# First attention's first pair scored in fp32 from full keys and queries, masks turned by TensorE; idle matmuls in the second and fourth attention

## The chip, the cores and the metric

One Trainium2 chip, 8 cores, each with one batch element of 256 queries and 512 context rows. The metric is the device time of the slowest core in microseconds. Three runs of the kernel before took 356.55, 357.13 and 360.82 us; the median is 357.13 us.

## The reference

Four layers, each a normalised cross-attention and a normalised feed-forward part. The change acts in attention 1 (mask by query and key, biases), and adds idle matmuls in attention 2 (mask by key) and 4 (additive bias). All three have 16 heads of 8 dimensions:

```python
query = _split_heads(q @ Wq + bq)
key_ = _split_heads(k @ Wk + bk)
value = _split_heads(v @ Wv + bv)
scores = jnp.einsum('bhqd,bhkd->bhqk', query, key_) * scale
scores = jnp.where(mask == 0, NEG_INF, scores)
attn = jax.nn.softmax(scores, axis=-1)
ctx = jnp.einsum('bhqk,bhkd->bhqd', attn, value)
...
return ctx @ Wo + bo
...
x = x + _L0_xattn_ref(_layernorm(x, axis=-1), ctx_1024, ctx_1024, mask_Bx1xSxS2_ik1, ...)
```

## The kernel before

Everything of a core's batch element stays in its SBUF; matmuls write eight banks of PSUM. The keys of a narrow attention are split into three bf16 parts, written to DRAM and loaded back as "slots": 96 partitions that hold the parts of one head, with two more for the row's maximum, so that one bf16 matmul gives exact scores less the maximum. "Leading" matmuls score with the first part alone, VectorE takes the row maxima from them with the mask added, GpSimd splits the maxima, TensorE turns them into the slots, and ScalarE copies the slots of a pair of heads and takes the exponentials. In the first attention four pairs of heads are led ahead of the first scores, in the others two. TensorE adds the mask by matmul in the early heads, VectorE adds it in three of four blocks of the later ones. "keep_warm" issues matmuls whose result nobody reads. The feed-forward part follows each attention.

Of the kernel before, what the change touches and what calls it, by code (L numbers as in the profile page):

```python
# [16 lines left out]
P = 128  # L17
# [185 lines left out]
class NarrowKV(Stage):  # L203


    def __init__(self, core, layer, banks, ks_free):
        only = int(layer == 1)
        super().__init__(core, f"kv{layer}", {"k_mm": 1, "v_mm": 1, "k_ev": 1, "ch": 2, "split": 1, "v_cp": 1, "kd_out": 16 * PARTS,
                                              "ks_in": 16 * PARTS, "ks_rest": 16 * PARTS, "km": only, "km_in": 16 * only}, kind="kv")
# [37 lines left out]
    def vector_v(self, dve):  # L247

        c, s = self.core, self.s
        dve.wait_ge(*c.rows_in.at(16))  # L250
        dve.wait_ge(*s["v_mm"].at(1))
        bv = c.rows[:, ROWS["bv"]:ROWS["bv"] + D].rearrange("p (o h d) -> p o h d", o=1, h=HEADS).to_broadcast([P, KC, HEADS, DH])
        dve.tensor_tensor(self.vs[:, :, :, 0:DH], self.banks[1][:, :].rearrange("p (k h d) -> p k h d", k=KC, h=HEADS), bv, ALU.add
                          ).then_inc(s["v_cp"].sem, 1)
# [19 lines left out]
    def sync_out(self, sp):  # L274
        c, s = self.core, self.s
        if self.before is not None:

            sp.wait_ge(*self.before.s["ks_in"].at(16 * PARTS))
            sp.wait_ge(*self.before.s["ks_rest"].at(16 * PARTS))
        for part in range(PARTS):  # L280
# [16 lines left out]
    def sync_rest(self, sp):  # L297

        self.load(sp, slice(1, GROUP), self.s["ks_rest"])
# [9 lines left out]
class NarrowAttention(Stage):  # L309
# [5 lines left out]
    def __init__(self, core, layer, norm, kv, lead=2):  # L315
        self.layer, self.norm, self.kv, self.lead = layer, norm, kv, lead
        self.masked, self.biased = layer == 0, layer == 3
        halves = 2 * HEADS
        super().__init__(core, f"attn{layer}", {
            "q_mm": 1, "q_p0": 2, "qz": GROUP, "ch": 2, "q_split": 1, "s1": HEADS, "maxed": halves, "m_high": HP, "m_ready": HP, "m_tr": HP,  # L320
# [7 lines left out]
    def on_dve(self, i):  # L328

        return self.biased and (i % 2 != 0 or i % 8 == 6) or self.masked and i >= 4 * self.lead and i % 4 != 0  # L330
# [30 lines left out]

    def project_gpsimd(self, pool):
# [7 lines left out]

    def slots(self, pe, b):
# [3 lines left out]
        wait(pe, s["slots_cp"], b)  # L375
        for k in range(2):
            for n in range(PARTS):
                if b == 0 and k == 0:

                    pe.wait_ge(*(s["q_p0"].at(1), s["ch"].at(2), s["q_split"].at(1))[n])  # L380
                pe.matmul(c.ps[7][PART_ROWS * n:PART_ROWS * n + PART_ROWS, k * S:k * S + S], c.pick[:, head_at(2 * b + k), :],  # L381
                          c.qparts[:, n, :], start=True, stop=True, skip_group_check=True)

    def shifts(self, pe, b):
# [3 lines left out]
        for k in range(2):  # L388
            for q in range(QC):
                at = k * S + q * P  # L390
                ins = pe.matmul(c.ps[7][SHIFT_ROW:SHIFT_ROW + SHIFT_PARTS, at:at + P], c.mparts[:, q, 2 * b + k, :], c.identb[:, :],  # L391
# [3 lines left out]
    def gpsimd(self, pool):  # L395

        c, s = self.core, self.s
        for b in range(HP):
            pool.wait_ge(*s["maxed"].at(4 * b + 4))
            m, parts = c.mx[:, :, 2 * b:2 * b + 2], c.mparts[:, :, 2 * b:2 * b + 2, :]  # L400
            high = parts[:, :, :, 0:1].rearrange("p q n o -> p q (n o)")
# [17 lines left out]
    def scores(self, pe, n, hf):  # L419
# [3 lines left out]
        if i >= 2 and self.on_dve(i - 2):  # L423
# [39 lines left out]

    def before_scores(self, pe):
# [22 lines left out]
    def tensor(self, pe, project_values=None):  # L487
# [3 lines left out]
        keep_warm(c, pe, c.ps[0], 3)  # L491
        self.leading(pe, 0)
        self.leading(pe, 1)
        if project_values is not None:
            project_values(pe)
        pe.wait_ge(*c.picks.at(PART_SLOTS))
        self.slots(pe, 0)
        pe.wait_ge(*s["q_p0"].at(2))
        keep_warm(c, pe, c.ps[6], 2)
        self.leading(pe, 2)  # L500
        keep_warm(c, pe, c.ps[6], 3)
        self.shifts(pe, 0)
        self.leading(pe, 3)
        for u in range(4, 2 * lead):
            keep_warm(c, pe, c.ps[6], 3)
            self.leading(pe, u)
        self.before_scores(pe)
        self.pair_scores(pe, 0)
        self.slots(pe, 1)
        for b in range(HP):  # L510
# [3 lines left out]
            self.values_at(pe, b, 0)  # L514
            if b == HP - 2:
# [9 lines left out]
            self.values_at(pe, b, 1)  # L525
            if b + 2 < HP:
# [27 lines left out]
    def scalar(self, act):  # L554
        c, s = self.core, self.s

        def slots_out(b):
            act.wait_ge(*s["m_tr"].at(b + 1))
            act.activation(c.qs[0:MASK_ROW, 2 * b:2 * b + 2, :], c.ps[7][0:MASK_ROW, :].rearrange("p (h q) -> p h q", h=2),  # L559
# [23 lines left out]
        slots_out(0)  # L583
        for b in range(HP):
# [8 lines left out]
        values_out(GROUPS - 1)  # L593
        for q in range(QC):
            act.wait_ge(*s["a_tr"].at(q + 1))
            act.activation(c.attT[:, q * P:q * P + P], c.ps[(6, 2)[q]][:, 0:P], ACT.Copy).then_inc(s["a_cp"].sem, 1)

    def vector_max(self, dve, values_in=None):
# [11 lines left out]
        def unit(u):  # L610
            dve.wait_ge(*s["s1"].at(u + 1))
            b, q = divmod(u, QC)
            for k in range(2):
                n = 2 * b + k
                if self.masked and u < QC:
                    dve.wait_ge(*c.mrow_done.at(u + 1))
# [927 lines left out]
def build(nc, dram, out):  # L1544
    core = Core()
    with ExitStack() as ctx:
# [55 lines left out]
        for of in (c.attn_w, c.kparts, c.vs):  # L1602
# [43 lines left out]
        c.mask_in, c.mcol_in = m["mask_in"], m["mcol_in"]  # L1646
# [13 lines left out]
        kv0 = NarrowKV(c, 0, (c.ps[7], c.ps[5]), None)  # L1660
        at0 = NarrowAttention(c, 0, n0, kv0, lead=4)
# [365 lines left out]
```

## Time and profile before

| what | value |
|---|---|
| median of 3 runs (lowest, highest) | 357.13 us (356.55, 360.82) |
| profiled execution, own time | 359.75 us |
| its span, slowest core (4) | 357.7 us |
| PE / PEld / DVE / ACT / POOL busy | 92% / 55% / 59% / 48% / 23% |
| chain that ended last | PE 65%, DVE 12%, issue 9%, ACT 5%, DMA 4%, POOL 4% |
| core 4, chain: key parts to DRAM | 10.05 us, takes 4.77 us |
| core 4, chain: slots back from DRAM | 16.11 us, takes 6.08 us |
| last value matmuls of attention 1, core 0 (chain) | 50.57 us, 1.96 us |

The span of a profile runs from the first to the last instruction of one core, and is shorter than the time of that execution. PE is TensorE's matmuls, PEld its weight loads, DVE VectorE, ACT ScalarE, POOL GpSimd. The granted clock of TensorE is 1.00 at full speed (2.4 GHz) and 0.50 at the lower level (1.2 GHz). These lines of the page show it in 40 slices of 8.9 us on core 4:

```profile
PE   6889989999989999899998899999889989999885
...
PEclk9989999999985799999999999999999999899999
```

### The profile page before, as it was taken

The page shows a single profiled execution, that of the slowest core. Times are in us where ns is not written, and L with a number is a line of the kernel's source. Part 1 is how long each engine was busy: PE and PEld are TensorE (multiplying, and loading weights), DVE is VectorE, ACT ScalarE, POOL GpSimd, SP SyncE. Part 2 cuts the span into 40 slices and gives each one's busy share as a digit, 9 for nine tenths or more (in the row PEclk, how much of TensorE's full clock was granted, in tenths as well). Part 3 has the DMA queues.
Part 4 walks back from the last instruction along what each step waited for, and adds up shares of the span by engine and source line. Part 5 has one row for each costly group of instructions (what it writes and reads, how often), then busy time and mean ns, then how long its engine had stood idle before and what let it go on. Part 6 is the DMA issues. An engine that isn't in the chain of part 4 may idle for free.

```text
span 357.7 us, 6408 instructions; the slowest of 8 cores (348.8 to 357.7 us)
## 1 busy us (share of the span) xinstructions
PE 329.0 (92%) x2386; PEld 196.2 (55%) x2386; DVE 212.5 (59%) x583; ACT 170.6 (48%) x350; POOL 81.4 (23%) x141
## 2 busy tenths in 40 slices
PE   6889989999989999899998899999889989999885
PEld 3335434334733444798994455565579934455363
DVE  4977663835457583464453778858431259796553
ACT  3127873573146685334343554543354325566351
POOL 3301120019120010030001087674173021000000
PEclk9989999999985799999999999999999999899999
DMA  7699983002897005200009300000600000000000
GB/s 166 170 187 334 302 268 82 3 0 57 187 241 208 2 5 143 62 1 2 0 9 325 137 2 2 0 2 0 214 3 2 1 0 2 2 0 3 0 2 15
DMA packets 10690, 28.08 MB, mean 78 GB/s; under 512 B 1627, under 2 KB 5284, under 8 KB 10276
## 3 DMA queue, kind: packets, MB, share of 16 engines
q1 hardware_dynamic: 10228, 26.83, 27.1%
q10 hardware_dynamic: 432, 0.85, 0.8%
q8 instruction: 19, 0.31, 0.4%
q14 instruction: 11, 0.09, 0.1%
HBM read 26.18 MB, written 1.44 MB: 77 GB/s over the span
## 4 chain that ended last, share of the span: by engine, by line
PE 65%; DVE 12%; issue 9%; ACT 5%; DMA 4%; POOL 4%; SPq 0%; POOLq 0%; DVEq 0%; ACTq 0%
PE ps L857 10%; PE ps L872 8%; PE ps L433 5%; PE ps L451 4%; PE ps L1210 4%; PE ps L1227 3%; PE ps L432 3%; PE ps L416 3%; PE ps L114 2%; PE ps L1108 2%; PE ps L1104 2%; DVE sc L629 2%; DMA ks<-k_slots 2%; PE ps L381 2%; PE ps L391 2%
## 5 line engine op out<-in xcount | busy, mean ns | idle before, releaser
L619 DVE CUSTOM_DVE_ANT_0 junk<-ps,masks 128x512 bf16<-128x512 f32 x64 | 41.3, 687 | 15.4 <-PE ps L416 15.0
L576 ACT ACTIVATE pbuf<-ps 128x512 f32<-128x512 f32 x64 | 35.6, 594 | 20.6 <-PE ps L433 20.4
L857 PE MATMUL ps<-xn,weights_a 128*128 128x256 f32 x192 | 44.5, 381 | 0.8 <-ACT xn L199 0.5
L114 PE MATMUL ps<-identb 128*128 128x512 bf16 (+1 forms) x147 | 39.3, 391 | 2.5 <-DVE ps L1918 2.5
L433 PE MATMUL ps<-qs,ks 98*128 98x256 bf16 (+1 forms) x192 | 38.4, 298 | 0.7 <-ACT pbuf L576 0.4
L857 PEld LDWEIGHTS ps<-xn,weights_a 128*128 128x128 f32 x192 | 35.3, 191 | 5.3 <-ACT xn L199 0.6
L451 PE MATMUL ps<-pbuf,vs 128*9 128x256 f32 x384 | 29.2, 396 | 1.9 <-ACT pbuf L576 1.3
L891 ACT ACTIVATE pbuf<-ps,cols 128x256 f32<-128x256 f32 x32 | 15.1, 474 | 25.3 <-PE ps L857 23.9
L1362 DVE TENSOR_REDUCE mx<-ps 128x1 f32<-128x512 f32 x32 | 20.6, 685 | 10.5 <-PE ps L1178 10.4
L1318 ACT ACTIVATE pbuf<-ps 128x512 f32<-128x512 f32 x32 | 17.4, 595 | 16.8 <-PE ps L1210 16.8
L1350 POOL TENSOR_TENSOR sc<-pbuf 128x512 f32<-128x512 f32 x15 | 19.1, 1270 | 24.2 <-ACT pbuf L1318 23.2
L907 DVE SCALAR_TENSOR_TENSOR xs<-ps,gate_we,xs 128x128 f32<-128x128 f32 x32 | 10.0, 348 | 24.1 <-PE ps L872 23.8
L576 ACT ACTIVATE pbuf<-sc 128x512 f32<-128x512 f32 x32 | 19.9, 630 | 8.9 <-DVE sc L629 8.8
L917 DVE SCALAR_TENSOR_TENSOR pbuf<-ps,cols,pbuf 128x256 f32<-128x256 f32 x32 | 15.2, 483 | 13.5 <-ACT pbuf L891 13.5
L433 PEld LDWEIGHTS ps<-qs,ks 98*128 98x128 bf16 (+1 forms) x192 | 17.6, 103 | 10.0 <-issue 3.3
L559 ACT ACTIVATE qs<-ps 98x512 bf16<-98x512 f32 x24 | 14.2, 592 | 18.3 <-PE ps L391 18.3
L114 PEld LDWEIGHTS ps<-identb 128*128 128x128 bf16 x147 | 13.8, 103 | 16.5 <-issue 5.7
L402 POOL CAST mparts<-mx 128x4 bf16<-128x4 f32 x24 | 5.0, 209 | 78.3 <-DVE mx L619 78.3
L416 PE MATMUL ps<-kparts,xn 32*128 32x512 bf16 x96 | 20.1, 425 | 2.4 <-DVE xn L355 1.7
L619 DVE CUSTOM_DVE_ANT_0 junk<-ps,wide 128x512 bf16<-128x512 f32 x32 | 20.6, 685 | 0.7 <-PE ps L416 0.6
L895 ACT ACTIVATE pbuf<-ps,cols 128x256 f32<-128x256 f32 x32 | 14.2, 474 | 12.6 <-PE ps L857 12.6
L181 POOL TENSOR_TENSOR norm_st<-norm_st,half 128x2 f32<-128x2 f32 x8 | 5.7, 707 | 55.0 <-DVE norm_st L171 55.0
(247 smaller groups left out, 573.6 us busy)
## 6 DMA issues: line engine op xcount, KB each, us to landing
weights_a<-in_ffn_w SPq DMA_DIRECT2D x8, 512.0 KB, 11.7
weights_a<-in_ffn_w SPq DMA_DIRECT2D x2, 2048.0 KB, 13.3
ks<-k_slots SPq DMA_DIRECT2D x9, 384.0 KB, 7.0
wide<-in_wide_w SPq DMA_DIRECT2D x1, 2048.0 KB, 23.6
weights_b<-in_ffn_w SPq DMA_DIRECT2D x4, 512.0 KB, 26.4
weights_a<-in_ffn_w1a SPq DMA_DIRECT2D x4, 512.0 KB, 9.5
weights_a<-in_ffn_w1b SPq DMA_DIRECT2D x4, 512.0 KB, 11.2
k_slots<-kparts SPq DMA_DIRECT2D x9, 128.0 KB, 2.3
```

Source lines behind the costliest of these rows:

```text
L114: pe.matmul(bank[:, 0:columns], core.identb[:, :], over(core.identb[:, :], columns // P), start=True, stop=True)
L416: ins = pe.matmul(c.ps[2 * (u % 2) + k][:, :], c.qz[r, i, q * P:q * P + P], self.k16[r, :], start=True, stop=True)
L433: ins = pe.matmul(o, c.ks[0:R, h, kc * P:kc * P + P], c.qs[0:R, n, :], start=not extra, stop=True)
L451: ins = pe.matmul(self.value_bank(g)[32 * i:32 * i + DH + 1, 0:S], c.vs[self.layer][:, kc, head_at(GROUP * g + i), :], c.pT[g % 2][:, i, k ...
L576: act.activation(c.pT[g % 2][:, n % GROUP, 2 * hf:2 * hf + 2, :], scores, ACT.Exp).then_inc(s["exped"].sem, 1)
L619: dve.tensor_tensor_reduce(c.junk[:, k, :], c.ps[2 * (u % 2) + k][:, :], other[q], 1.0, -3.4e38, ALU.add, ALU.max, c.mx[:, q, n:n + 1]).th ...
L857: ins = pe.matmul(c.ps[i % 4][:, g * S:g * S + S], w[:, e, f * P:f * P + P], c.xnT[:, :], start=True, stop=True)
L872: ins = pe.matmul(self.out(e - 1, t), self.h[(e - 1) % 2][:, f, t * P:t * P + P], self.w2[:, e - 1, f, :], start=(f == 0), stop=(f == FC - 1))
L917: dve.scalar_tensor_tensor(out=self.h[e % 2][:, f, :], in0=c.ps[i % 4][:, S:2 * S], scalar=self.column(1, e, f), in1=self.act_a[i % 2][:, ...
L1318: act.activation(self.pT[p % 2][:, k, 2 * hf:2 * hf + 2, :], self.scored[k][:, :].rearrange("p (k q) -> p k q", k=2), ACT.Exp).then_inc(s[ ...
L1350: pool.tensor_tensor(c.half_sum[:, :, :], pT[:, h % 2, 0:2, :], pT[:, h % 2, 2:4, :], ALU.add).then_inc(s["halved"].sem, 1)
L1362: dve.tensor_reduce(c.mx[:, q, h:h + 1], self.leads[k][:, :], AX.X, ALU.max).then_inc(s["maxed"].sem, 1)
```

## The change

The key and query of the first pair of heads in the first attention are kept whole, in fp32, and scored without slots; their maxima are turned into rows of the same partitions and subtracted by a matmul. The mask by columns is no longer loaded but turned from the mask by rows by TensorE and copied by ScalarE; GpSimd makes the second half of the mask by rows. The value bias is added after the weighted sum, per column. Three pairs (0 to 2) are led ahead of pair 1's scores, where four were led ahead of pair 0's. VectorE adds the mask in every second block from the third head on. The loads of the rows and of the second attention's weights are issued behind those of the slots, and the slots come in three loads, not two. In the second and fourth attention two idle matmuls are issued at each half of the first two steps (in the first attention at the second half of its first step).

```diff
@@ -244,14 +246,11 @@
         act.activation(self.vs[:, :, :, 0:DH], self.banks[1][:, :].rearrange("p (k h d) -> p k h d", k=KC, h=HEADS),
                        ACT.Copy).then_inc(s["v_cp"].sem, 1)
 
-    def vector_v(self, dve):
-
-        c, s = self.core, self.s
-        dve.wait_ge(*c.rows_in.at(16))
-        dve.wait_ge(*s["v_mm"].at(1))
-        bv = c.rows[:, ROWS["bv"]:ROWS["bv"] + D].rearrange("p (o h d) -> p o h d", o=1, h=HEADS).to_broadcast([P, KC, HEADS, DH])
-        dve.tensor_tensor(self.vs[:, :, :, 0:DH], self.banks[1][:, :].rearrange("p (k h d) -> p k h d", k=KC, h=HEADS), bv, ALU.add
-                          ).then_inc(s["v_cp"].sem, 1)
+    def scalar_full(self, act):
+
+        c, s = self.core, self.s
+        act.wait_ge(*s["ch"].at(1))
+        act.activation(c.k_direct, self.banks[0][:, :], ACT.Identity, bias=c.bqk[:, 1:2]).then_inc(s["k_full"].sem, 1)
 
     def gpsimd_mask(self, pool):
...
@@ -296,7 +297,11 @@
 
     def sync_rest(self, sp):
 
-        self.load(sp, slice(1, GROUP), self.s["ks_rest"])
+        if self.layer == 0:
+            self.load(sp, slice(1, 2), self.s["ks_rest"])
+            self.load(sp, slice(2, GROUP), self.s["ks_last"])
+        else:
+            self.load(sp, slice(1, GROUP), self.s["ks_rest"])
 
     def load(self, sp, heads, signal):
...
         self.masked, self.biased = layer == 0, layer == 3
+
+        self.direct = int(layer == 0)
         halves = 2 * HEADS
         super().__init__(core, f"attn{layer}", {
-            "q_mm": 1, "q_p0": 2, "qz": GROUP, "ch": 2, "q_split": 1, "s1": HEADS, "maxed": halves, "m_high": HP, "m_ready": HP, "m_tr": HP,
+            "q_mm": 1, "q_p0": 2, "qz": GROUP, "q_direct": int(layer == 0), "ch": 2, "q_split": 1, "s1": HEADS, "maxed": halves, "m_high": HP, "m_ready": HP, "m_tr": HP,
             "slots_cp": HP, "s2": halves, "biased": self.dve_blocks(halves), "exped": halves, "pv": GROUPS, "u_cp": GROUPS, "u_tr": GROUPS,
...
 
-        return self.biased and (i % 2 != 0 or i % 8 == 6) or self.masked and i >= 4 * self.lead and i % 4 != 0
+        return self.biased and (i % 2 != 0 or i % 8 == 6) or self.masked and i >= 4 * self.direct and (i % 4 != 0 if i >= 4 * (HP - self.lead) else i % 2 != 0)
 
     def dve_blocks(self, i):
...
+    def direct_queries(self, act):
+
+        c, s = self.core, self.s
+        act.wait_ge(*c.own_done.at(1))
+        act.wait_ge(*s["q_p0"].at(2))
+        act.activation(c.q_direct, c.qfull[:, :], ACT.Copy, scale=c.own[:, 0:1]).then_inc(s["q_direct"].sem, 1)
+
     def project_gpsimd(self, pool):
 
...
+    def slot_bank(self, b):
+
+        return self.core.ps[5 if self.direct and b == self.direct else 7]
+
     def slots(self, pe, b):
 
         c, s = self.core, self.s
 
-        wait(pe, s["slots_cp"], b)
+        if b != self.direct or b == 0:
+            wait(pe, s["slots_cp"], b)
         for k in range(2):
             for n in range(PARTS):
-                if b == 0 and k == 0:
+                if b == self.direct and k == 0:
 
                     pe.wait_ge(*(s["q_p0"].at(1), s["ch"].at(2), s["q_split"].at(1))[n])
-                pe.matmul(c.ps[7][PART_ROWS * n:PART_ROWS * n + PART_ROWS, k * S:k * S + S], c.pick[:, head_at(2 * b + k), :],
+                pe.matmul(self.slot_bank(b)[PART_ROWS * n:PART_ROWS * n + PART_ROWS, k * S:k * S + S], c.pick[:, head_at(2 * b + k), :],
                           c.qparts[:, n, :], start=True, stop=True, skip_group_check=True)
 
...
+            if b < self.direct:
+                parts = c.m_wide[:, :, 2 * b:2 * b + 2, 0:SHIFT_PARTS]
+            if b == 0 and self.direct:
+                pool.wait_ge(*c.direct_made.at(3))
...
@@ -420,7 +443,10 @@
 
         c, s = self.core, self.s
         i, h, bank, R = 2 * n + hf, head_at(n), c.ps[4 + hf], self.rows
-        if i >= 2 and self.on_dve(i - 2):
+        if 2 * self.direct <= n < 2 * self.direct + 1 and self.direct:
+
+            pe.wait_ge(*s["exped"].at(i - 2))
+        elif i >= 2 and self.on_dve(i - 2):
             wait(pe, s["biased"], self.dve_blocks(i - 1))
         else:
...
 
+    def direct_bank(self, hf, k):
+
+        return self.core.ps[4 + 2 * hf + k]
+
+    def direct_scores(self, pe, b, hf):
+
+        c, s = self.core, self.s
+        if b == 0 and hf == 0:
+            pe.wait_ge(*c.mcol_done.at(2))
+            pe.wait_ge(*self.kv.s["k_full"].at(1))
+            pe.wait_ge(*s["q_direct"].at(1))
+        for k in range(2):
+            pe.matmul(self.direct_bank(hf, k)[:, :], c.identb[:, :], c.mcol[:, 2 * hf:2 * hf + 2, :], start=True, stop=False, skip_group_check=True)
+        for kk in range(2):
+            kc = 2 * hf + kk
+            for k in range(2):
+                j = 2 * b + k
+                r = slice(PART_ROWS * j, PART_ROWS * j + PART_ROWS)
+                pe.matmul(self.direct_bank(hf, k)[:, kk * S:kk * S + S], c.k_direct[r, kc * P:kc * P + P], c.q_direct[r, :],
+                          start=False, stop=False, skip_group_check=True)
+
+    def direct_shift(self, pe, b, hf):
+
+        c, s = self.core, self.s
+        if hf == 0:
+            pe.wait_ge(*s["slots_cp"].at(b + 1))
+        for k in range(2):
+            j = 2 * b + k
+            r = slice(PART_ROWS * j, PART_ROWS * j + PART_ROWS)
+            pe.matmul(self.direct_bank(hf, k)[:, :], c.minus[r, :], over(c.rows_direct[r, :], 2), start=False, stop=True,
+                      skip_group_check=True).then_inc(s["s2"].sem, 1)
+
+    def turn_bank(self, b):
+
+        return self.core.ps[6]
+
+    def direct_turn(self, pe, b):
+
+        c, s = self.core, self.s
+        if b == 0:
+            pe.wait_ge(*c.direct_made.at(3))
+        pe.wait_ge(*s["m_ready"].at(b + 1))
+        for k in range(2):
+            j = 2 * b + k
+            r = slice(PART_ROWS * j, PART_ROWS * j + PART_ROWS)
+            for q in range(QC):
+                ins = pe.matmul(self.turn_bank(b)[r, q * P:q * P + P], c.m_wide[:, q, j, :], c.identb[:, :], start=True, stop=True,
+                                skip_group_check=True)
+        ins.then_inc(s["m_tr"].sem, 1)
+
+    def turn_mask(self, pe):
+
+        c = self.core
+        pe.wait_ge(*c.mrow_done.at(1))
+        pe.wait_ge(*c.mrow_second.at(1))
+        for kc in range(KC):
+            for q in range(QC):
+                at = kc % 2 * S + q * P
+                ins = pe.matmul(c.ps[4 + kc // 2][:, at:at + P], c.mrow[:, q, kc * P:kc * P + P], c.identb[:, :], start=True, stop=True,
+                                skip_group_check=True)
+            if kc % 2 == 1:
+                ins.then_inc(c.mcol_turned.sem, 1)
+
     def before_scores(self, pe):
 
...
         pe.wait_ge(*s["slots_cp"].at(b + 1))
+        if 2 * b == 2 * GROUP and self.layer == 0:
+            pe.wait_ge(*self.kv.s["ks_last"].at(16 * PARTS))
...
@@ -488,30 +579,17 @@
         c, s, lead = self.core, self.s, self.lead
         for signal in self.bank_waits:
             pe.wait_ge(*signal)
-        keep_warm(c, pe, c.ps[0], 3)
-        self.leading(pe, 0)
-        self.leading(pe, 1)
-        if project_values is not None:
-            project_values(pe)
-        pe.wait_ge(*c.picks.at(PART_SLOTS))
-        self.slots(pe, 0)
-        pe.wait_ge(*s["q_p0"].at(2))
-        keep_warm(c, pe, c.ps[6], 2)
-        self.leading(pe, 2)
-        keep_warm(c, pe, c.ps[6], 3)
-        self.shifts(pe, 0)
-        self.leading(pe, 3)
-        for u in range(4, 2 * lead):
-            keep_warm(c, pe, c.ps[6], 3)
-            self.leading(pe, u)
-        self.before_scores(pe)
-        self.pair_scores(pe, 0)
-        self.slots(pe, 1)
-        for b in range(HP):
+        if self.direct:
+            self.tensor_direct(pe, project_values)
+        else:
+            self.tensor_open(pe)
+        for b in range(self.direct, HP):
             more = b + lead < HP
             if more:
                 self.leading(pe, 2 * (b + lead))
             self.values_at(pe, b, 0)
+            if b < 2 - self.direct:
+                keep_warm(c, pe, c.ps[6], 2)
             if b == HP - 2:
                 pe.wait_ge(*s["maxed"].at(2 * HEADS))
                 self.turn_back(pe, 0)
@@ -523,6 +601,8 @@
             if more:
                 self.leading(pe, 2 * (b + lead) + 1)
             self.values_at(pe, b, 1)
+            if b < 2:
+                keep_warm(c, pe, c.ps[6], 2)
             if b + 2 < HP:
                 self.slots(pe, b + 2)
             if b + 1 < HP:
@@ -539,6 +619,54 @@
             pe.wait_ge(*s["a_cp"].at(q + 1))
             pe.matmul(c.ps[4 + q][:, 0:D], c.attT[:, q * P:q * P + P], c.attn_w[self.layer][:, 3, :], start=True, stop=True).then_inc(s["wo"].sem, 1)
 
+    def tensor_direct(self, pe, project_values):
+
+        c, s = self.core, self.s
+        keep_warm(c, pe, c.ps[0], 3)
+        self.leading(pe, 0)
+        self.leading(pe, 1)
+        self.turn_mask(pe)
+        pe.wait_ge(*s["q_p0"].at(2))
+        project_values(pe)
+        self.leading(pe, 2)
+        self.direct_scores(pe, 0, 0)
+        self.leading(pe, 3)
+        pe.wait_ge(*self.kv.s["v_cp"].at(1))
+        self.direct_turn(pe, 0)
+        keep_warm(c, pe, c.ps[7], 1)
+        self.direct_shift(pe, 0, 0)
+        self.leading(pe, 4)
+        self.direct_scores(pe, 0, 1)
+        self.direct_shift(pe, 0, 1)
+        pe.wait_ge(*c.picks.at(PART_SLOTS))
+        pe.wait_ge(*s["exped"].at(2))
+        self.slots(pe, 1)
+        self.shifts(pe, 1)
+        self.leading(pe, 5)
+        pe.wait_ge(*s["exped"].at(4))
+        keep_warm(c, pe, c.ps[7], 2)
+        self.before_scores(pe)
+        self.pair_scores(pe, 1)
+        self.slots(pe, 2)
+
+    def tensor_open(self, pe):
+
+        c, s = self.core, self.s
+        keep_warm(c, pe, c.ps[0], 3)
+        self.leading(pe, 0)
+        self.leading(pe, 1)
+        pe.wait_ge(*c.picks.at(PART_SLOTS))
+        self.slots(pe, 0)
+        pe.wait_ge(*s["q_p0"].at(2))
+        keep_warm(c, pe, c.ps[6], 2)
+        self.leading(pe, 2)
+        keep_warm(c, pe, c.ps[6], 3)
+        self.shifts(pe, 0)
+        self.leading(pe, 3)
+        self.before_scores(pe)
+        self.pair_scores(pe, 0)
+        self.slots(pe, 1)
+
     def turned(self, g, q):
 
         bank = self.core.ps[3][:, q * S:q * S + S] if g >= GROUPS // 2 else self.core.ps[q][:, 0:S]
@@ -556,7 +684,7 @@
 
         def slots_out(b):
             act.wait_ge(*s["m_tr"].at(b + 1))
-            act.activation(c.qs[0:MASK_ROW, 2 * b:2 * b + 2, :], c.ps[7][0:MASK_ROW, :].rearrange("p (h q) -> p h q", h=2),
+            act.activation(c.qs[0:MASK_ROW, 2 * b:2 * b + 2, :], self.slot_bank(b)[0:MASK_ROW, :].rearrange("p (h q) -> p h q", h=2),
                            ACT.Copy).then_inc(s["slots_cp"].sem, 1)
...
@@ -580,8 +708,25 @@
             act.activation(c.uT[g][:, :], self.value_bank(g)[:, 0:S], ACT.Copy).then_inc(s["u_cp"].sem, 1)
         if self.layer == 1:
             act.wait_ge(*c.ones_row.at(1))
-        slots_out(0)
-        for b in range(HP):
+
+        def rows_out(b):
+            act.wait_ge(*s["m_tr"].at(b + 1))
+            r = slice(2 * PART_ROWS * b, 2 * PART_ROWS * b + 2 * PART_ROWS)
+            act.activation(c.rows_direct[r, :], self.turn_bank(b)[r, 0:S], ACT.Copy).then_inc(s["slots_cp"].sem, 1)
+
+        def direct_exponentials(b, hf):
+            for k in range(2):
+                act.wait_ge(*s["s2"].at(4 * b + 2 * hf + k + 1))
+                act.activation(c.pT[0][:, 2 * b + k, 2 * hf:2 * hf + 2, :], self.direct_bank(hf, k)[:, :].rearrange("p (k q) -> p k q", k=2),
+                               ACT.Exp).then_inc(s["exped"].sem, 1)
+        if self.direct:
+            rows_out(0)
+            direct_exponentials(0, 0)
+            slots_out(1)
+            direct_exponentials(0, 1)
+        else:
+            slots_out(0)
+        for b in range(self.direct, HP):
             exponentials(2 * b)
             if b + 1 < HP:
...
         act.wait_ge(*s["u_cp"].at(GROUPS - 1))
         values_out(GROUPS - 1)
+        if self.layer == 0:
+            act.wait_ge(*c.bv_in.at(16))
         for q in range(QC):
             act.wait_ge(*s["a_tr"].at(q + 1))
-            act.activation(c.attT[:, q * P:q * P + P], c.ps[(6, 2)[q]][:, 0:P], ACT.Copy).then_inc(s["a_cp"].sem, 1)
-
-    def vector_max(self, dve, values_in=None):
+            to, of = c.attT[:, q * P:q * P + P], c.ps[(6, 2)[q]][:, 0:P]
+            if self.layer == 0:
+
+                act.activation(to, of, ACT.Identity, bias=c.bv).then_inc(s["a_cp"].sem, 1)
+            else:
+                act.activation(to, of, ACT.Copy).then_inc(s["a_cp"].sem, 1)
+
+    def vector_max(self, dve):
         c, s, lead = self.core, self.s, self.lead
         if self.masked:
...
@@ -613,7 +765,7 @@
             for k in range(2):
                 n = 2 * b + k
                 if self.masked and u < QC:
-                    dve.wait_ge(*c.mrow_done.at(u + 1))
+                    dve.wait_ge(*(c.mrow_done, c.mrow_second)[u].at(1))
 
                 wait(dve, s["maxed"], 2 * u + k - 1)
                 dve.tensor_tensor_reduce(c.junk[:, k, :], c.ps[2 * (u % 2) + k][:, :], other[q], 1.0, -3.4e38, ALU.add, ALU.max,
...
-        if self.masked:
-            self.mask_rows(dve, 0)
-        unit(0)
-        if self.masked:
-            self.mask_rows(dve, 1)
-        unit(1)
-        unit(2)
-        unit(3)
-        early = 2 if lead == 2 else GROUP
-        for i in range(1, early):
-            self.head_rows(dve, i).then_inc(s["qz"].sem, 1)
-        if self.masked:
-            self.mask_columns(dve)
-            values_in(dve)
-        for u in range(4, 2 * lead):
+        early = GROUP if self.direct else 2
+        for u in range(2 * lead):
             unit(u)
-        for b in range(HP):
+            if u == 1 and self.direct:
+                self.head_rows(dve, 1).then_inc(s["qz"].sem, 1)
+        if not self.direct:
+            self.head_rows(dve, 1).then_inc(s["qz"].sem, 1)
+        for u in range(2 * lead, 2 * (self.direct + lead)):
+            unit(u)
+            if u == 2 * lead + 1:
+                for i in range(2, early):
+                    self.head_rows(dve, i).then_inc(s["qz"].sem, 1)
+        for b in range(self.direct, HP):
             if self.on_dve(4 * b):
                 add_bias(4 * b)
...
@@ -661,17 +809,18 @@
                 for i in range(early, GROUP):
                     self.head_rows(dve, i).then_inc(s["qz"].sem, 1)
 
-    def mask_rows(self, dve, q):
+    def mask_rows(self, eng, q, signal):
         c = self.core
-        dve.wait_ge(*c.mask_in.at(16))
-        dve.tensor_scalar(c.mrow[:, q, :], c.mraw[:, q, :], 0.0, -BIG, ALU.is_equal, ALU.mult).then_inc(c.mrow_done.sem, 1)
-
-    def mask_columns(self, dve):
+        eng.wait_ge(*c.mask_in.at(16))
+        eng.tensor_scalar(c.mrow[:, q, :], c.mraw[:, q, :], 0.0, -BIG, ALU.is_equal, ALU.mult).then_inc(signal.sem, 1)
+
+    def mask_columns(self, act):
+
         c = self.core
-        dve.wait_ge(*c.mcol_in.at(16))
         for half in range(2):
-            kc = slice(2 * half, 2 * half + 2)
-            dve.tensor_scalar(c.mcol[:, kc, :], c.mcolraw[:, kc, :], 0.0, -BIG, ALU.is_equal, ALU.mult).then_inc(c.mcol_done.sem, 1)
+            act.wait_ge(*c.mcol_turned.at(half + 1))
+            act.activation(c.mcol[:, 2 * half:2 * half + 2, :], c.ps[4 + half][:, :].rearrange("p (k q) -> p k q", k=2), ACT.Copy
+                           ).then_inc(c.mcol_done.sem, 1)
 
     def vector_out(self, dve):
...
@@ -1657,10 +1811,10 @@
 
         B23, B45 = c.ps[2:4], c.ps[4:6]
         n0 = Norm(c, "norm0", B45)
-        kv0 = NarrowKV(c, 0, (c.ps[7], c.ps[5]), None)
-        at0 = NarrowAttention(c, 0, n0, kv0, lead=4)
+        kv0 = NarrowKV(c, 0, (c.ps[7], c.ps[6]), None)
+        at0 = NarrowAttention(c, 0, n0, kv0)
         kv1 = NarrowKV(c, 1, c.ps[6:8], at0.s2_done)
-        at0.bank_waits, at0.late_waits = [kv0.s["ch"].at(1)], [kv0.s["v_cp"].at(1)]
+        at0.bank_waits, at0.late_waits = [], [kv0.s["ch"].at(1)]
...
@@ -1694,12 +1848,12 @@
                 sp.dma_start(c.ks[SHIFT_ROW:MASK_ROW, :, :], c.junk[0:SHIFT_PARTS, 1:2, :].to_broadcast([SHIFT_PARTS, HEADS, S2])
                              ).then_inc(c.shift_rows.sem, 16)
                 sp.dma_start(c.attn_w[0][:, 2:4, :], dram["attn_w0"][:, 2:4, :]).then_inc(c.attn_vo_in.sem, 16)
-                sp.dma_start(c.rows[:, :], dram["rows"].to_broadcast([P, NROWS])).then_inc(c.rows_in.sem, 16)
-                load(c.mcolraw, "mask_cols", m["mcol_in"])
                 kv0.sync_out(sp)
-                load(c.attn_w[1][:, :, :], "attn_w1", c.attn_w_in[1])
                 kv0.sync_in(sp)
                 kv0.sync_rest(sp)
+                sp.dma_start(c.rows[:, 0:ROWS["bv"]], dram["rows"][:, 0:ROWS["bv"]].to_broadcast([P, ROWS["bv"]])).then_inc(c.rows_in.sem, 16)
+                sp.dma_start(c.bv, dram["rows"][:, ROWS["bv"]:ROWS["bv"] + D].rearrange("o (p c) -> p (o c)", c=1)).then_inc(c.bv_in.sem, 16)
+                load(c.attn_w[1][:, :, :], "attn_w1", c.attn_w_in[1])
                 load(c.gw[:, :, :], "gate_w", c.gw_in)
                 for layer in (1, 2):
...
@@ -1769,6 +1923,7 @@
                 for layer in (0, 1):
                     pool.memset(c.vs[layer][:, :, :, DH:DH + 1], 1.0).then_inc(c.vs_ones.sem, 1)
                 n0.gpsimd(pool)
+                at0.mask_rows(pool, 1, c.mrow_second)
                 at0.project_gpsimd(pool)
                 at0.gpsimd(pool)
...
@@ -1882,7 +2037,11 @@
                 kv0.scalar(act)
                 n0.scalar(act)
                 at0.project_scalar(act)
+                kv0.scalar_full(act)
+                at0.direct_queries(act)
+                at0.mask_columns(act)
                 act.wait_ge(*c.vs_ones.at(2))
+                kv0.scalar_v(act)
                 at0.scalar(act)
                 kv1.scalar(act)
...
@@ -1921,12 +2080,18 @@
                 dve.wait_ge(*c.made.at(1))
                 dve.tensor_reduce(c.own[:, :], c.ident[:, :].rearrange("p (g i d) -> p i g d", i=GROUP, d=DH), AX.XY, ALU.add
                                   ).then_inc(c.own_done.sem, 1)
+                dve.memset(c.wide_zeros, 0.0).then_inc(c.direct_made.sem, 1)
+                dve.wait_ge(*c.direct_made.at(1))
+                for j in range(GROUP):
+                    ins = dve.memset(c.minus[PART_ROWS * j:PART_ROWS * j + SHIFT_PARTS, :], -1.0)
+                ins.then_inc(c.direct_made.sem, 2)
                 n0.vector(dve)
                 kv0.vector(dve)
                 at0.project_vector(dve)
+                at0.mask_rows(dve, 0, c.mrow_done)
                 dve.wait_ge(*c.kd_zeros.at(16))
                 dve.wait_ge(*c.shift_rows.at(16))
-                at0.vector_max(dve, kv0.vector_v)
+                at0.vector_max(dve)
                 dve.wait_ge(*c.cols_in.at(16))
                 at0.vector_out(dve)
                 n1.vector(dve)
```

## Rows read from the trace of the kernel before

**Rows 1.** Timeline of TensorE on core 0: start us, us, engine, line, operation, count

```profile
20.48 0.82 PE L114 MATMUL ps<-identb 128*128 128x512 bf16 x3
...
21.70 0.28 PE L432 MATMUL ps<-masks,identb 128*128 128x256 bf16 x1
...
25.31 0.28 PE L432 MATMUL ps<-masks,identb 128*128 128x256 bf16 x1
```

**Rows 2.** Busy time by stretch of core 4, then core 6, with clock and DMA

```profile
108.00:112.00 4.00, 4.00 (x28) 1.50 (x22) 2.41 (x8) 2.09 (x5) 0.27 (x2) 0.50 0.99 195
...
108.00:112.00 4.00, 3.43 (x31) 1.36 (x29) 3.82 (x14) 3.42 (x7) 0.40 (x2) 1.00 0.82 315
```

**Rows 3.** Span and mean granted clock of each core

```profile
core 0: 349.1 us, clock 1.000
...
core 4: 357.7 us, clock 0.965
...
core 6: 351.2 us, clock 1.000
```

More of the change, by code:

```diff
@@ L208, in __init__ @@
         super().__init__(core, f"kv{layer}", {"k_mm": 1, "v_mm": 1, "k_ev": 1, "ch": 2, "split": 1, "v_cp": 1, "kd_out": 16 * PARTS,
-                                              "ks_in": 16 * PARTS, "ks_rest": 16 * PARTS, "km": only, "km_in": 16 * only}, kind="kv")
+                                              "ks_in": 16 * PARTS, "ks_rest": 16 * PARTS, "km": only, "km_in": 16 * only,
+                                              "k_full": int(layer == 0), "ks_last": 16 * PARTS * (layer == 0)}, kind="kv")
         self.layer, self.banks, self.ks_free = layer, banks, ks_free
@@ L279, in sync_out @@
             sp.wait_ge(*self.before.s["ks_rest"].at(16 * PARTS))
+            if self.before.layer == 0:
+                sp.wait_ge(*self.before.s["ks_last"].at(16 * PARTS))
         for part in range(PARTS):
@@ L309, with __init__ @@
 class NarrowAttention(Stage):
-    def __init__(self, core, layer, norm, kv, lead=2):
-        self.layer, self.norm, self.kv, self.lead = layer, norm, kv, lead
+    def __init__(self, core, layer, norm, kv):
+        self.layer, self.norm, self.kv, self.lead = layer, norm, kv, 2
         self.masked, self.biased = layer == 0, layer == 3
+        self.direct = int(layer == 0)
         halves = 2 * HEADS
         super().__init__(core, f"attn{layer}", {
-            "q_mm": 1, "q_p0": 2, "qz": GROUP, "ch": 2, "q_split": 1, "s1": HEADS, "maxed": halves, "m_high": HP, "m_ready": HP, "m_tr": HP,
+            "q_mm": 1, "q_p0": 2, "qz": GROUP, "q_direct": int(layer == 0), "ch": 2, "q_split": 1, "s1": HEADS, "maxed": halves, "m_high": HP, "m_ready": HP, "m_tr": HP,
             "slots_cp": HP, "s2": halves, "biased": self.dve_blocks(halves), "exped": halves, "pv": GROUPS, "u_cp": GROUPS, "u_tr": GROUPS,
@@ L390, in shifts @@
                 at = k * S + q * P
-                ins = pe.matmul(c.ps[7][SHIFT_ROW:SHIFT_ROW + SHIFT_PARTS, at:at + P], c.mparts[:, q, 2 * b + k, :], c.identb[:, :],
+                ins = pe.matmul(self.slot_bank(b)[SHIFT_ROW:SHIFT_ROW + SHIFT_PARTS, at:at + P], c.mparts[:, q, 2 * b + k, :], c.identb[:, :],
                                 start=True, stop=True, skip_group_check=True)
@@ L1635, in build @@
         c.mraw = c.pbuf[:, 0:1024].bitcast(I32).rearrange("p (q k) -> p q k", q=QC)
-        c.mcolraw = c.pbuf[:, 1024:2048].bitcast(I32).rearrange("p (k q) -> p k q", k=KC)
-        misc = {n: Sig(sem(n)) for n in ["x_in", "ctx_in", "cols_in", "rows_in", "made", "iotas", "ones_made", "mask_in", "mcol_in", "kmask_in", "gw_in", "wide_in",
-                                         "cidx_in", "adapt_in", "frow_in", "fcol_in", "own", "shift_rows", "mrow_done", "mcol_done", "attn_vo_in",
+        c.k_direct, c.q_direct = c.pbuf[:, 5120:5632], c.pbuf[:, 5632:5888]
+        c.rows_direct, c.minus = c.pbuf[:, 5888:6016].bitcast(BF16), c.pbuf[:, 6016:6080].bitcast(BF16)
+        c.wide_zeros = c.pbuf[:, 6016:6208]
+        c.m_wide = c.pbuf[:, 6080:6208].bitcast(BF16).rearrange("p (q n r) -> p q n r", q=QC, n=4)
+        c.bv = c.rows[:, ROWS["bv"]:ROWS["bv"] + 1]
+        misc = {n: Sig(sem(n)) for n in ["x_in", "ctx_in", "cols_in", "rows_in", "made", "iotas", "ones_made", "mask_in", "kmask_in", "gw_in", "wide_in",
+                                         "bv_in", "mcol_turned", "mrow_second", "direct_made", "cidx_in", "adapt_in", "frow_in", "fcol_in", "own", "shift_rows", "mrow_done", "mcol_done", "attn_vo_in",
                                          "fcol_ch", "fcol_done", "bqk_mm", "bqk_done", "w_turned", "cleared", "vs_ones", "ones_row", "zero", "kd_zeros", "picks", "wdec_zero", "stored", "euler_made"]}
@@ L1645, in build @@
         c.euler_made = m["euler_made"]
-        c.mask_in, c.mcol_in = m["mask_in"], m["mcol_in"]
+        c.mask_in, c.bv_in, c.mcol_turned, c.direct_made, c.mrow_second = (m[n] for n in (
+            "mask_in", "bv_in", "mcol_turned", "direct_made", "mrow_second"))
         c.mrow_done, c.mcol_done, c.fcol_done = m["mrow_done"], m["mcol_done"], m["fcol_done"]
```

## The prediction

> Two things bound the kernel where the change acts. In the first attention TensorE may not score a pair until the key slots have gone to DRAM and back; on core 0 idle matmuls and leading scores fill the time, pair 0 starts at 21.70 us and pair 1 at 25.31 us [rows 1]. From there TensorE, then the chain of VectorE add and ScalarE exponential, pace the stage. In the second attention core 4 runs at half the granted clock while core 6, with the same code, runs at full clock [rows 2], and core 4 sets the kernel's time: 357.7 us against 351.2 us [rows 3].
>
> The change scores pair 0 in the slot wait, from full keys, so that pair 1 comes first behind it: 25.31 - 21.70 = 3.6 us leave the path. The masks by column, rows and second weights move behind the slot loads, which should bring the slots in some 2 us earlier, and VectorE has only 12 maxima to do before, not 16. Against this, one pair of leading scores and four maxima (0.69 us each in the page) move into the loop, VectorE gets four more adds, and two idle matmuls are added. I count 4 us gained.
>
> The idle matmuls in the second and fourth attention cost 8 x 0.21 us each if none is hidden (three take 0.82 us with the pipeline's end [rows 1]). On core 6, 0.57 us of 4 was idle in that stretch [rows 2], so about half is hidden: 1.5 us lost in both. What they may return is the low clock of core 4, up to 357.7 - 351.2 = 6.5 us [rows 3].
>
> So core 6 goes from 351.2 to about 348.7 us. If one core of eight still loses clock in one stage, the kernel ends near 353; I take half of that chance, and expect 350.
>
> The strongest way to the other side: the first attention's opening now depends on a longer ScalarE chain (full keys, queries, turned masks, values, four exponentials) and has fewer idle matmuls, so that TensorE falls to the low clock there on the slowest core, and the second attention's loss of clock stays: nothing gained, 6 us lost there, 362 us.
>
> I predict 350 us, 344 to 356; faster by over 2% 0.47, within 2% 0.46, slower 0.07.

## The result and the profile after

The changed kernel took 353.06 us (median of 4 runs, 351.95 to 358.08) against 358.98 us of the kernel before, measured beside it. The ratio of the undisturbed executions is 0.9888, 95% interval 0.9845 to 0.9932: 1.1% or 4.0 us faster. The medians lie 5.9 us apart. In the slowest execution after, 358.08 us, core 3 had a mean clock of 0.970 and took 356.4 us. The ratio leaves out that execution and the one of 363.79 us before, and every time of an experiment below leaves out those in which two or more cores of a die were held at a lower clock for over 100 us, which any of these kernels can meet.

Cores of the profiled execution after (its own time 353.83 us), to be read against [rows 3]:

```profile
core 0: 350.6 us, clock 0.985
core 1: 347.9 us, clock 1.000
core 2: 347.9 us, clock 0.995
core 3: 348.4 us, clock 0.995
core 4: 346.6 us, clock 0.999
core 5: 352.1 us, clock 0.985
core 6: 346.9 us, clock 1.000
core 7: 346.7 us, clock 1.000
```

The four cores that lost no clock are at 346.6 to 347.9 us, and cores 2 and 3, at 0.995, at 347.9 and 348.4 us. Cores 0 and 5, at a mean clock of 0.985, are 4 to 5 us longer, and core 5 sets the time. The page of core 5, in 40 slices of 8.8 us, shows where:

```profile
PEclk9976999999999999999999999999999999999999
```

The clock is now low in the third and fourth slice, the first attention; before, on core 4, it was low in the twelfth to fourteenth, the second attention, and a little in the third. To see what each stage costs, take the start of the transposes that open each normalisation (timeline of TensorE, start us, us). Core 6 before:

```profile
9.71 0.63 PE L189 MATMUL ps<-ident,xn 128*128 128x128 f32 x2
...
60.10 0.59 PE L189 MATMUL ps<-ident,xn 128*128 128x128 f32 x2
...
98.55 0.59 PE L189 MATMUL ps<-ident,xn 128*128 128x128 f32 x2
...
138.89 0.59 PE L189 MATMUL ps<-ident,xn 128*128 128x128 f32 x2 [0.70 <-DVE xn L175]
```

Core 6 after:

```profile
8.94 0.38 PE L189 MATMUL ps<-ident,xn 128*128 128x128 f32 x2
...
54.22 0.58 PE L189 MATMUL ps<-ident,xn 128*128 128x128 f32 x2
...
92.67 0.58 PE L189 MATMUL ps<-ident,xn 128*128 128x128 f32 x2
...
133.91 0.58 PE L189 MATMUL ps<-ident,xn 128*128 128x128 f32 x2 [0.69 <-DVE xn L175]
```

Core 5 after:

```profile
8.93 0.38 PE L189 MATMUL ps<-ident,xn 128*128 128x128 f32 x2
...
59.41 0.58 PE L189 MATMUL ps<-ident,xn 128*128 128x128 f32 x2
```

From these and the same rows of the other cores:

| stretch | before, full clock | after, full clock | with low clock |
|---|---|---|---|
| first to second normalisation (attention 1) | 49.8 to 50.9 us | 45.3 to 45.8 us | before 52.2 and 52.3 (cores 4, 5); after 47.6 to 50.5 (cores 3, 0, 5) |
| third to fourth (attention 2) | 40.33 | 41.25 | before 45.69 (core 4) |
| seventh to eighth (attention 4) | 49.17 | 49.88 | before 50.44 (core 4); after 51.04 (core 2) |

The full-clock columns hold every core that lost no clock in the stretch. What happens at the low clock's start is seen on core 5 after, TensorE's timeline; in brackets the idle time before an instruction and what ended it:

```profile
18.97 0.38 PE L519 MATMUL ps<-pbuf 32*128 32x512 bf16 x2
19.28 0.29 PE L400 MATMUL ps<-qparts,pick 128*32 128x256 bf16 x3
...
19.61 0.39 PE L439 MATMUL ps<-kparts,xn 32*128 32x512 bf16 x2
21.38 0.60 PE L114 MATMUL ps<-identb 128*128 128x512 bf16 x2 [1.38 <-ACT pbuf L720]
21.82 0.31 PE L458 MATMUL ps<-masks,identb 128*128 128x256 bf16 x1
```

Busy time by stretch on the same core (PE, PEld, DVE, ACT, POOL, then clock, DMA share, GB/s):

```profile
20.00:22.00 2.00, 0.62 (x5) 0.37 (x5) 1.71 (x6) 1.33 (x3) 0.40 (x2) 0.98 0.99 123
22.00:24.00 2.00, 2.00 (x14) 0.77 (x12) 0.69 (x1) 0.64 (x2) 0.00 (x0) 0.50 1.00 165
24.00:30.00 6.00, 6.00 (x30) 2.24 (x28) 3.55 (x10) 3.01 (x5) 0.40 (x2) 0.50 1.01 236
```

TensorE has scored pair 0 and stands idle for 1.38 us until ScalarE has taken pair 0's last exponentials (L720). Two idle matmuls (L114) come behind that wait. Right after it the clock is 0.50, for 10.2 us. Core 6 has the same instructions and the same wait and stays at full clock, with its first score of pair 1 (L458) at 21.05 us:

```profile
20.61 0.60 PE L114 MATMUL ps<-identb 128*128 128x512 bf16 x2 [1.38 <-ACT pbuf L720]
21.05 0.27 PE L458 MATMUL ps<-masks,identb 128*128 128x256 bf16 x1
```

The data do not ask for the whole of that wait. Pair 0's scores lie in banks 4 to 7, and pair 1's first scores go to banks 4 and 5. ScalarE on core 6 after:

```profile
18.99 0.60 ACT L687 ACTIVATE qs<-ps 98x512 bf16<-98x512 f32 x1 [1.32 <-PE ps L410]
19.48 1.08 ACT L720 ACTIVATE pbuf<-ps 128x512 f32<-128x512 f32 x2
```

The exponentials at 19.48 us are the third and fourth and read banks 6 and 7. Banks 4 and 5 were read before, and pair 1's part of the slots (L687) was copied by 19.59 us. The key slots that pair 1 needs had landed too: their three loads were issued at 13.5 to 14.8 us and took at most 4.7 us. The code waits for the fourth exponential ahead of the two idle matmuls, which write bank 7. Without that wait pair 1 could have been scored from about 19.6 us, an estimate from these rows, and not from 21.05 us; no run moved the wait.

### The profile page after: what moved, and what is told of

The parts are those of the page before. It is cut to its first block, busy times and chain, and to the rows that moved or that the text cites. A ratio compares the mean times of both kernels' runs of the same rounds, so it can differ in the third digit from the quotient of the medians.

```text
span 352.1 us, 6445 instructions; the slowest of 8 cores (346.6 to 352.1 us)
## 1 busy us (share of the span) xinstructions
PE 325.2 (92%) x2392; PEld 194.7 (55%) x2392; DVE 214.0 (61%) x588; ACT 173.8 (49%) x355; POOL 83.3 (24%) x142
## 4 chain that ended last, share of the span: by engine, by line
PE 71%; DVE 11%; issue 9%; ACT 4%; POOL 4%; POOLq 0%; DVEq 0%; ACTq 0%
PE ps L1006 10%; PE ps L1021 8%; PE ps L459 5%; PE ps L114 5%; PE ps L477 4%; PE ps L1359 4%; PE ps L1376 3%; PE ps L439 3%; PE ps L458 3%; PE ps L1257 2%; PE ps L1253 2%; PE ps L410 2%; PE ps L1354 2%; PE ps L400 2%; POOL norm_st L181 1%
## 5 line engine op out<-in xcount | busy, mean ns | idle before, releaser
L114 PE MATMUL ps<-identb 128*128 128x512 bf16 (+1 forms) x151 | 41.3, 392 | 3.9 <-DVE ps L2077 2.5
L704 ACT ACTIVATE pbuf<-ps 128x512 f32<-128x512 f32 x56 | 31.6, 595 | 12.4 <-PE ps L459 12.1
L459 PE MATMUL ps<-qs,ks 98*128 98x256 bf16 (+1 forms) x184 | 33.5, 284 | 0.9 <-ACT qs L687 0.5
L477 PE MATMUL ps<-pbuf,vs 128*9 128x256 f32 x384 | 28.3, 386 | 1.5 <-ACT pbuf L704 1.3
L704 ACT ACTIVATE pbuf<-sc 128x512 f32<-128x512 f32 x36 | 22.5, 631 | 11.9 <-DVE sc L781 11.8
L1467 ACT ACTIVATE pbuf<-ps 128x512 f32<-128x512 f32 x32 | 17.4, 596 | 16.8 <-PE ps L1359 16.8
L114 PEld LDWEIGHTS ps<-identb 128*128 128x128 bf16 x151 | 14.0, 103 | 19.1 <-issue 7.0
L1066 DVE SCALAR_TENSOR_TENSOR pbuf<-ps,cols,pbuf 128x256 f32<-128x256 f32 x32 | 15.2, 482 | 13.6 <-ACT pbuf L1040 13.5
L459 PEld LDWEIGHTS ps<-qs,ks 98*128 98x128 bf16 (+1 forms) x184 | 16.4, 101 | 8.5 <-issue 2.1
L439 PE MATMUL ps<-kparts,xn 32*128 32x512 bf16 x96 | 18.8, 397 | 1.8 <-DVE xn L362 1.8
L687 ACT ACTIVATE qs<-ps 98x512 bf16<-98x512 f32 x23 | 13.6, 591 | 11.1 <-PE ps L410 10.9
```

What stands on the lines that cost most here:

```text
L114: pe.matmul(bank[:, 0:columns], core.identb[:, :], over(core.identb[:, :], columns // P), start=True, stop=True)
L439: ins = pe.matmul(c.ps[2 * (u % 2) + k][:, :], c.qz[r, i, q * P:q * P + P], self.k16[r, :], start=True, stop=True)
L459: ins = pe.matmul(o, c.ks[0:R, h, kc * P:kc * P + P], c.qs[0:R, n, :], start=not extra, stop=True)
L477: ins = pe.matmul(self.value_bank(g)[32 * i:32 * i + DH + 1, 0:S], c.vs[self.layer][:, kc, head_at(GROUP * g + i), :], c.pT[g % 2][:, i, k ...
L704: act.activation(c.pT[g % 2][:, n % GROUP, 2 * hf:2 * hf + 2, :], scores, ACT.Exp).then_inc(s["exped"].sem, 1)
L1066: dve.scalar_tensor_tensor(out=self.h[e % 2][:, f, :], in0=c.ps[i % 4][:, S:2 * S], scalar=self.column(1, e, f), in1=self.act_a[i % 2][:, ...
```

## The experiments

Two theories concern the idle matmuls in attention 2 and 4 (A: they hold the clock there; B: they do not), three the loss in attention 1 (C: the idle stretch; D: the small matmuls before it; E: only the amount of work).

**Without the idle matmuls in attention 2 and 4.**

```diff
-            if b < 2 - self.direct:
-                keep_warm(c, pe, c.ps[6], 2)
...
-            if b < 2:
+            if b < 2 and self.direct:
                 keep_warm(c, pe, c.ps[6], 2)
```

> The change without its idle matmuls in the second and fourth attention; all else of it stays. Full-clock stretches from the second and fourth normalisation should return to 40.3 us and 49.2 us (from 41.25 and 49.9), 1.6 us less on an undisturbed core. Theory A (the idle matmuls are what keeps TensorE at full clock in attention 2): a core falls to the low clock there again in some executions and loses up to 5 us, so the slowest core stays at 353 us or goes to 356. Rival B (the low clock in attention 2 was no matter of these matmuls): no core loses clock there, and the kernel takes 353.1 - 1.6 = 351.4 us, ratio to the kernel before 0.984.

Measured: 353.19 and 355.01 us, against 358.64 us of the kernel before on the same chip. On seven cores the stretches went back to 40.3 and 49.2 us, so the idle matmuls cost 0.9 and 0.7 us. Six of the eight profiled cores lost 3.4 to 10.2 us of full clock in attention 1, whose code is that of the change. Core 2 fell to the low clock in attention 2 for 17 us (45.7 us). In the execution of 353.19 us the slowest core had a mean clock of 0.985, as with the loss in attention 1. The time lies where theory A had it, but one core is no proof; the next run is the test.

**Only the idle matmuls, on the kernel before.**

```diff
             self.values_at(pe, b, 0)
+            if b < 2 and self.layer != 0:
+                keep_warm(c, pe, c.ps[6], 2)
...
             self.values_at(pe, b, 1)
+            if b < 2 and self.layer != 0:
+                keep_warm(c, pe, c.ps[6], 2)
```

> The kernel before, with only the idle matmuls in the second and fourth attention added (eight in each). Undisturbed cores: 1.6 us longer, 350.7 to 353 us. Theory A: no core loses clock in attention 2, the slowest core is one with the short loss in attention 1 (2 us) at about 354 us, kernel time 355.5, ratio 0.99. Rival B: a core still loses clock in attention 2, 359 us + 1.6 = 360.6 us, ratio 1.005.

Measured: 360.84 us, as rival B had it, against 358.64 us. Two cores, 2 and 5, ran 20 us of attention 2 at the low clock and took 49.33 us for it, 8.1 us more than the other six; core 4 of the kernel before had taken 45.69 us, 5.4 us more than the others. Core 5 of this kernel, TensorE's timeline:

```profile
101.70 0.39 PE L416 MATMUL ps<-kparts,xn 32*128 32x512 bf16 x2
102.03 1.46 PE L114 MATMUL ps<-identb 128*128 128x512 bf16 x3
103.42 0.58 PE L391 MATMUL ps<-identb,mparts 128*2 128x128 bf16 x4
...
106.87 1.04 PE L114 MATMUL ps<-identb 128*128 128x512 bf16 x2
```

At 102.03 three idle matmuls of the old kernel take 1.46 us instead of 0.8: the clock falls there. The first pair that this part of the change adds is issued at 106.87 us, 4.8 us behind the fall. It cannot prevent it, and as long as the clock is low each pair costs 1.04 us. Theory A falls. All five profiled falls in attention 2, in any of these kernels, lie at the same place, 5.5 to 5.7 us behind the start of the third normalisation's transposes; at full clock the first added pair comes 9.0 us behind them.

The opening of attention 1 is the old one here, and core 3 lost 10.2 us of full clock in it (55.4 us for the stretch), behind a wait for the slots; core 1 waited longer and lost none (core 3, then core 1):

```profile
22.81 0.37 PE L432 MATMUL ps<-masks,identb 128*128 128x256 bf16 x1 [1.09 <-DMA ks<-k_slots]
...
23.20 0.27 PE L432 MATMUL ps<-masks,identb 128*128 128x256 bf16 x1 [1.41 <-DMA ks<-k_slots]
```

**The idle stretch filled.** Six idle matmuls stand ahead of the wait in place of two behind it. Bank 4 is free there; bank 7 is still read.

```diff
         self.leading(pe, 5)
+        keep_warm(c, pe, c.ps[4], 6)
         pe.wait_ge(*s["exped"].at(4))
-        keep_warm(c, pe, c.ps[7], 2)
```

> The change, with its two idle matmuls behind the wait for pair 0's exponentials replaced by six ahead of that wait, where TensorE stood idle for 1.38 us. An undisturbed core loses none of them on the path: 0.3 to 0.4 us less in attention 1. Theory C (TensorE falls to the low clock at 20 us because of this idle stretch): no core shows the 10 us at low clock, the slowest core has 347.5 us, and the kernel takes 349 us, ratio 0.973. Rival D (it is the pair's scoring before, small matmuls on 32 rows and in fp32, that loses the clock): some core loses it in each run as in the change, and the kernel takes 352.7 us, ratio 0.988.

Measured: every execution was one of those left out, so its time says nothing (median 369.75 us). But none of its eight profiled cores lost clock in attention 1, and all took 44.8 to 45.5 us for it. Two of them, 0 and 5, lost 6.8 and 3.4 us of full clock in attention 4 (52.54 and 51.04 us).

**The change again, for comparison.** Same file as the change.

> The change itself again, on the same chip as the next two, for comparison. From four executions: in each, one to three of the eight cores lose 4 to 5 us at the low clock near 20 us (mean clock about 0.985), the others take 346 to 349 us. Expected here: the same, 353 us, ratio to the kernel before 0.989; stage from the first to the second normalisation 45.3 us at full clock and 47.6 to 50.5 us with the loss.

Measured: 353.36 and 354.73 us; the kernel before on the same chip 358.79 to 362.10 us. In the profile six of eight cores lost 3 to 10 us of full clock in attention 1, with 46.9 to 50.5 us for the stretch. Core 1 by stretch, idle from 18.57 to 19.95 us:

```profile
18.00:20.00 2.00, 0.62 (x13) 0.21 (x6) 1.38 (x5) 1.57 (x3) 0.01 (x1) 0.91 0.86 182
20.00:22.00 2.00, 2.00 (x8) 0.99 (x8) 0.32 (x2) 0.12 (x1) 0.39 (x2) 0.50 0.99 202
```

Here the clock fell inside the idle stretch, at about 19.6 us. In the fifteen falls of attention 1 with this opening (the change twice, and once without its later idle matmuls: 24 profiled cores) the clock fell 1.0 to 2.2 us behind the start of the stretch.

**The idle stretch filled, again.** Same edit as above.

> The same kernel as the one with six idle matmuls ahead of the wait for pair 0's exponentials, a second time. Theory C (the idle stretch loses the clock): again no core loses clock between the first and second normalisation, whose stretch is 44.8 to 45.5 us on every core; the kernel takes 349 us where nothing else loses clock. Rival D (the small matmuls before it): cores at a mean clock of 0.985 come back, and the slowest core takes 351 us.

Measured: 349.87 us, 3.5 to 4.9 us less than the change beside it, with all cores between 345.8 and 348.1 us at a clock of 0.999 or 1.000. In the profile none of eight cores lost clock in attention 1 (44.8 to 45.6 us). Core 1, timeline and stretches:

```profile
17.95 0.39 PE L439 MATMUL ps<-kparts,xn 32*128 32x512 bf16 x2
18.27 1.47 PE L114 MATMUL ps<-identb 128*128 128x512 bf16 x6
19.71 0.28 PE L458 MATMUL ps<-masks,identb 128*128 128x256 bf16 x1
```

```profile
18.00:20.00 2.00, 2.00 (x15) 0.81 (x12) 1.62 (x6) 1.57 (x3) 0.19 (x1) 1.00 0.99 237
20.00:22.00 2.00, 2.00 (x22) 1.15 (x21) 1.49 (x5) 1.28 (x3) 0.21 (x1) 1.00 0.93 192
```

TensorE's busy time from 18 to 20 us went from 0.62 to 2.00 us, and the clock of the two slices from 0.91 and 0.50 to 1.00. Rival D falls: the small matmuls are all still there.

**The same six idle matmuls, 3 us earlier.**

```diff
         self.direct_shift(pe, 0, 0)
+        keep_warm(c, pe, c.ps[7], 6)
         self.leading(pe, 4)
```

> The change with six more idle matmuls put right behind the first half of pair 0's scores, some 3 us earlier, and the wait for the exponentials left as it is: as much more work for TensorE as in the kernel with the stretch filled, but the idle stretch of about 1.4 us stays. The second half of pair 0's scores comes 1.3 us later, so an undisturbed core takes 46.5 us from the first to the second normalisation, 1.3 us more than the change. Theory C (it is the idle stretch itself): cores still lose 2 to 5 us at the low clock there, kernel time 354.5 us. Rival E (only the amount of work in the opening counts, wherever it lies): no core loses clock there, kernel time 350.5 us.

Measured: 354.21 us, where theory C had 354.5 and rival E 350.5. Two of eight profiled cores lost clock in attention 1. Core 0, timeline and stretches:

```profile
19.87 0.39 PE L439 MATMUL ps<-kparts,xn 32*128 32x512 bf16 x2
21.64 0.60 PE L114 MATMUL ps<-identb 128*128 128x512 bf16 x2 [1.38 <-ACT pbuf L721]
```

```profile
20.00:22.00 2.00, 0.62 (x4) 0.14 (x3) 1.70 (x6) 1.57 (x3) 0.24 (x2) 1.00 0.96 171
22.00:24.00 2.00, 2.00 (x16) 0.94 (x14) 0.63 (x2) 0.60 (x1) 0.16 (x1) 0.58 1.05 162
```

The stretch of 1.38 us is still there and the clock falls behind it. Two profiled cores in place of six is fewer, but the mean clocks of all executions on this chip bear theory C out. Of the cores with a mean clock above 0.95, 23 of 32 stood at 0.995 or below with the change, 3 of 32 with the stretch filled, and 20 of 36 here. A mean clock does not tell the stage; these kernels differ only in the first attention. So rival E falls: what counts is where the six matmuls stand. Core 4 of this run also fell in attention 2, for 20 us, with the idle matmuls in place (49.36 us).

## Why the prediction was too low

The forecast was 350 us (344 to 356), a gain of 2%. The change was faster, and 353.06 us lies in the range, but the gain was 1.1%.

The main cause of the measured outcome: an undisturbed core became 3 to 4 us shorter (4.6 to 5.1 us won in the first attention, 1.6 us spent on idle matmuls), and the slowest core then lost 4 to 5 us to a low clock that the change itself makes frequent, behind an idle stretch of TensorE of 1.38 us in the first attention. With six idle matmuls in that stretch, in place of two behind it, the kernel took 349.87 us against 353.36 and 354.73 us of the change on the same chip (some 0.4 us of it because the two had stood on the path), and none of sixteen profiled cores lost clock there, against nine of sixteen with the change. With six idle matmuls added 3 us ahead of the stretch, which stayed, the kernel took 354.21 us, and 20 of 36 cores had a mean clock of 0.995 or below, against 23 of 32 with the change and 3 of 32 with the stretch filled (cores above 0.95, all executions on that chip).

- **Pair 0 scored ahead of the slots, 4 us gained.** Right, and a little small: 4.6 to 5.1 us. An undisturbed core took 45.3 to 45.8 us from the first to the second normalisation, where it had taken 49.8 to 50.9. All of it is won before pair 1: the first score of pair 1 came 17.16 us behind the first normalisation's transposes on core 0 before (25.31 - 8.15) and 12.11 us on core 6 after (21.05 - 8.94). The loop behind it is no shorter. The slots did come earlier: before, three of eight cores waited for them, up to 14.6 us behind those transposes; after, TensorE waited last for pair 0's exponentials.
- **The idle matmuls in attention 2 and 4 cost 1.5 us.** Right: 41.25 against 40.33 us and 49.88 against 49.17 us, 1.6 us in all; without them both went back.
- **They may return core 4's low clock, up to 6.5 us.** Wrong. The slowest core before had run 17 us of the second attention at the low clock. No core did in the profiled execution of the change, but that was luck: added alone to the kernel before, the idle matmuls left two cores at the low clock for 20 us of attention 2, and the kernel took 360.84 us. On one of these cores the clock fell at 102.0 us, and the first of the added matmuls was issued at 106.87 us.
- **One core may still lose clock, and ends near 353; half of that chance taken.** This is the step that failed. In each of the four executions of the change at least one core had a mean clock of 0.985 or less. The profiled executions give the account. Core 6, undisturbed in both: 351.2 - 346.9 = 4.3 us won (0.8 of it before the first normalisation, which starts anywhere from 7.8 to 9.7 us on the cores of the two profiles). The slowest core before was 357.7 - 351.2 = 6.5 us above core 6, the slowest after 352.1 - 346.9 = 5.2 us. In sum 4.3 + 6.5 - 5.2 = 5.6 us, the difference of the two spans. Losses on the slowest of eight cores are the rule, so the whole of 353 belonged in the sum, not half.
- **The sum itself.** Its terms, 351.2, 348.7 and 353 us, are spans of a core, but the forecast is of the kernel's time, which was 2.1 us above the slowest span before (359.75 and 357.7 us) and 1.7 us after (353.83 and 352.1 us). Half of the way from 348.7 to 353 is 350.9 us of span, so about 352.6 us of time, and the whole way 354.7 us. That the measured 353.06 us lies between them is in part luck: an undisturbed core ended at 346.9 us, 1.8 us below the forecast 348.7.
- **The strongest way to the other side** was a longer ScalarE chain in the first attention's opening and the low clock behind it. That named the place and the cause, and it priced the loss at 6 us, measured 5.2; but it stood at a chance of 0.07 as part of a worst case, because it came only together with the loss in the second attention. They are separate: the one in attention 1 is frequent with this change (15 of 24 profiled cores with its opening, 3 of 16 with the old one), the one in attention 2 comes now and then with or without its idle matmuls (2 of 16 profiled cores without, 3 of 48 with; whether they make it rarer stays open).

The granted clock is 1.00 or 0.50 around this stretch, and with the same wait of 1.38 us core 5 fell to 0.50 and core 6 stayed at 1.00. The Trainium skill, "TensorE: Matmul & The Clock Gate", Part 1, says that the lower clock is the default and that activity releases it, judged by a monitor that runs freely and not in step with the kernel. The two cores agree with the second; with the first it agrees that no core fell there once the stretch was filled.

Whether the stretch is needed at all stays open. It ends with pair 0's fourth exponential, but by the code and the rows pair 1's first scores had their banks and slots about 1 us before that. Moving that wait behind pair 1's scores was not tried.

## What to carry to other kernels

When work is moved ahead of a wait, look for the wait that takes its place, and who ends it; here a ScalarE chain of four exponentials took the place of the slot transfer. Then ask whether all that follows needs the whole of it. Put idle matmuls ahead of the wait, in a bank that nobody reads, and not behind it: there two of them cost 0.4 us of path, and nine of sixteen cores lost clock all the same. Where the metric is the slowest of eight cores, a loss that three to six of the eight meet is a fixed term of the sum, and one profile's slow core shows its size but not that a fix placed behind its start will work. Add up spans with spans, and put the step from the span to the kernel's time in as a term.

## What was not expected of the hardware

- An idle stretch as short as 1.38 us, in a stretch that was otherwise busy, sufficed for a fall to half clock that lasted 3.4 to 10.2 us and cost up to 5.2 us. With the old opening less was enough: in two profiles three of sixteen cores fell, for 3.4, 3.4 and 10.2 us, each behind a wait for the slots of 0.85 to 1.09 us. Two other cores waited 0.94 and 1.41 us there and kept full clock, so the length of the stretch alone does not decide.
- The long falls in the second attention all start at one place of the program, 5.5 to 5.7 us behind the third normalisation's transposes, in five of 64 profiled cores. What decides which core falls is not shown.
- Idle matmuls that do not prevent a fall make it dearer: attention 2 took 45.7 us with 17 us at the low clock without them (two cores), and 49.3 to 49.4 us with 20 us at the low clock with them (three cores).
